# A transformer layer on eight cores: deeper lookahead in the projection stage, and K and V of four heads spread between attention steps

**Profiler page.** How to read it: one execution, slowest core, us unless ns; L and a number is a source line. 1 busy time by engine, 2 the same in 40 slices (tenths; PEclk the granted TensorE clock), 3 DMA queues, 4 the chain that set the end, 5 groups by cost and what they waited for, 6 DMA issues and landing times.

```text
span 2453.6 us, 39589 instructions; the slowest of 8 cores (2435.3 to 2453.6 us)
## 1 busy us (share of the span) xinstructions
PE 2239.6 (91%) x15260; PEld 1180.5 (48%) x15260; DVE 863.7 (35%) x1536; ACT 1504.2 (61%) x1443; POOL 45.4 (2%) x75
## 2 busy tenths in 40 slices
PE   2688889999999999988999989799999999999996
PEld 1344445555555555544555554344444444444443
DVE  2566733333333333322244444221121122112158
ACT  2644459999999999999999983322322232222324
POOL 1000010000000000000000100000000000000000
PEclk9799999999999999999999999899999999999998
DMA  8455541011110100120454644633443334433463
GB/s 219 144 182 179 170 93 26 13 39 48 39 48 29 36 1 1 23 48 1 74 108 91 119 120 162 240 137 137 163 176 142 137 143 174 163 138 137 167 236 146
DMA packets 56519, 273.15 MB, mean 111 GB/s; under 512 B 14736, under 2 KB 14736, under 8 KB 32656
## 3 DMA queue, kind: packets, MB, share of 16 engines
q1 hardware_dynamic: 45216, 234.51, 26.5%
q0 software_dynamic: 9936, 35.69, 8.6%
q10 hardware_dynamic: 1184, 0.43, 0.1%
HBM read 276.92 MB, written 29.36 MB: 125 GB/s over the span
## 4 chain that ended last, share of the span: by engine, by line
PE 74%; DVE 8%; ACT 7%; issue 6%; DMA 5%; DVEq 0%; SPq 0%; ACTq 0%; POOL 0%
PE woP L62 35%; PE pv L512 14%; PE sc L62 9%; PE fP L62 8%; ACT ex L496 5%; PE kvP L62 3%; PE qP L62 2%; DMA wstg<-wkv 1%; PE tpP L66 1%; DVE rpF L310 1%; DMA W<-wkv 1%; DMA xresF<-x 1%; DVE rpF L313 1%; DMA wo<-wo 1%; DVE bst L253 1%
## 5 line engine op out<-in xcount | busy, mean ns | idle before, releaser
L496 ACT ACTIVATE ex<-sc,ebias 128x1024 bf16<-128x1024 f32 x1024 | 1061.0, 1188 | 74.4 <-PE sc L62 65.6
L871 ACT ACTIVATE pan<-stg 128x2048 bf16<-128x2048 f32 x128 | 234.3, 1898 | 612.7 <-PE woP L62 603.2
L512 PE MATMUL pv<-ex,VT 128*128 128x256 bf16 x4096 | 539.0, 275 | 5.6 <-DVE nsA L525 4.9
L512 PEld LDWEIGHTS pv<-ex,VT 128*128 128x128 bf16 x4096 | 360.3, 98 | 151.9 <-issue 115.7
L62 PE MATMUL sc<-QT,KT 64*128 64x256 bf16 x4096 | 336.9, 274 | 43.2 <-ACT ex L496 41.8
L62 PEld LDWEIGHTS sc<-QT,KT 64*128 64x128 bf16 x4096 | 151.6, 94 | 250.5 <-issue 234.3
L62 PE MATMUL woP<-xn2Tb,pan 128*128 128x512 bf16 x1024 | 233.1, 381 | 7.0 <-DVE hidb L1017 5.7
L62 PE MATMUL woP<-xn2Ta,pan 128*128 128x512 bf16 x1024 | 233.2, 381 | 6.6 <-DVE hida L1017 5.5
L62 PE MATMUL woP<-pan,hidb 128*128 128x512 bf16 x1024 | 223.5, 379 | 0.0
L62 PE MATMUL woP<-pan,hida 128*128 128x512 bf16 x1024 | 223.5, 379 | 0.0
L525 DVE COPY nsA<-pv 128x512 f32<-128x512 f32 x64 | 44.1, 690 | 388.3 <-PE pv L512 388.3
(11 more groups left out here) (104 smaller groups left out, 1558.6 us busy)
## 6 DMA issues: line engine op xcount, KB each, us to landing
stg<-upw SPq DMA_DIRECT2D x64, 1024.0 KB, 7.2
stg<-dnw SPq DMA_DIRECT2D x64, 1024.0 KB, 7.4
xb<-x SPq DMA_DIRECT2D x32, 1024.0 KB, 5.9
wo<-wo POOLq DMA_DIRECT2D x48, 512.0 KB, 7.7
xsp<-xnT_rg SPq DMA_DIRECT2D x24, 512.0 KB, 5.4
xnT_rl<-xsp SPq DMA_DIRECT2D x24, 512.0 KB, 3.4
out<-dacc SPq DMA_DIRECT2D x16, 512.0 KB, 2.9
wstg<-wkv SPq DMA_DIRECT2D x4, 1024.0 KB, 26.3
```

Source lines behind the costliest of these rows:

```text
L496: t_e[s] = p.s(lambda e: e.activation(ex[s % NE][:], sc[s % 3][:], AF.Exp, bias=ebias[:], scale=0.125))
L512: t_pv[s] = p.do("tensor", lambda e, o=o, r=r, c=c, first=first, last=last: e.matmul(pv[:, r * 256:(r + 1) * 256], VT[:, o:o + 128], ex[s ...
L871: t_sign[n, k] = p.s(lambda e: e.activation(pan[n % 2][:, k * 2048:(k + 1) * 2048], stg[sl][:], AF.Sign))
```

**Timings so far.**

- median time of 3 runs: 2464.87 us (lowest 2456.34)
- profiled execution, its own time: 2455.18 us
- its span, slowest core: 2453.6 us
- PE (TensorE matmul) busy: 2239.6 us, 91%
- ACT (ScalarE) busy: 1504.2 us, 61%
- DVE (VectorE) busy: 863.7 us, 35%
- mean granted TensorE clock: 0.975 to 0.982 by core

**Reference program.**

```python
# 32 query heads, 8 K/V heads, head size 64; FFN hidden size 8192
h = layernorm(x)
q, k, v = rope(h @ wq), rope(h @ wk), h @ wv
attn = softmax(q @ k.T / 8) @ v            # 4 query heads per K/V head
x = x + layernorm(attn @ wo)
h = layernorm(x)
out = relu(h @ sign(up_weight).T * up_scale) @ sign(down_weight).T * down_scale * output_scale
x = x + layernorm(out)
```

**Patch.** The first stage gets four buffers for x in place of two, and its steps are taken apart: statistics are issued four tiles ahead, normalization three, the transpose two. The loads of wq move from the start into the loop, and the tables for RoPE of tiles 8 on move to another queue. K and V of heads 4-5 and of heads 6-7 become two fills of 32 tiles each, with matmuls of 256 columns in place of 512, two tiles to a PSUM bank; the bank is copied to SBUF at once and RoPE, the copy of V and the transposes read the copy. The stored tiles are reloaded once for each of the two fills. Q tiles go in pairs. The order of the fills is new, the credit per step is 1.13 up to step 768 and 1.25 after it (capped at 4.0) in place of 1.75 (capped at 2.5), and the output projection may start on the heads that are done. At the start of the FFN the last LayerNorm is issued in pieces between matmuls, and the scaling of the down scales moves to the third panel. The host arranges the weights of K and V for the two fills.

```diff
@@ -136,10 +137,10 @@
         aoT = [at(f"aoT{i}", Z + 128 + 16 * i, 16 * 512, BF16) for i in range(2)]
         QT = [[at(f"QT{h}{i}", Z + 160 + 8 * h + 4 * i, 4 * 512, BF16) for i in range(2)] for h in range(2)]
 
-        wstg = [at(f"wstg{i}", Z + kb, 2048, F32) for i, kb in enumerate((56, 64, 72, 184))]
+        wstg = [at(f"wstg{i}", Z + kb, 2048, F32) for i, kb in enumerate((184, 68, 160, 168))]
         wkv0 = at("wkv0", Z + 112, 16 * 512, BF16)
         wq0 = [at(f"wq0_{i}", Z + 128 + 16 * i, 16 * 512, BF16) for i in range(2)]
-        xb = [at(f"xb{i}", Z + 16 + 8 * i, 2048, F32) for i in range(2)]
...
@@ -245,19 +246,33 @@
...
 
-        def front(t):
+        t_ag = [None] * NT
...
             if t >= NT:
                 return
             b = t % 2
             p.wait("vector", t_x[t], bst_free[b])
             t_st = [p.v(lambda e, k=k: e.bn_stats(bst[b][:, k * 6:k * 6 + 6],
-                                                  xb[b][:, k * 512:(k + 1) * 512])) for k in range(4)]
-            ln_scalars(b, t_st)
+                                                  xb[t % 4][:, k * 512:(k + 1) * 512])) for k in range(4)]
+            p.wait("vector", *t_st)
+            t_ag[t] = p.v(lambda e: e.bn_aggr(mv[b][:, 0:2], bst[b][:]))
+            p.wait("vector", t_ag[t])
+            t_ng[t] = p.v(lambda e: e.tensor_scalar(mv[b][:, 5:6], mv[b][:, 0:1], -1.0, None, ALU.mult))
+
+        def norm(t):
+
+            if t >= NT:
+                return
+            b = t % 2
+            ln_rstd(b, t_ag[t], t_ng[t])
             p.wait("scalar", t_x[t], xn_free[b])
-            t_xn[t] = p.s(lambda e: e.activation(xn[b][:], xb[b][:], AF.Identity,
+            t_xn[t] = p.s(lambda e: e.activation(xn[b][:], xb[t % 4][:], AF.Identity,
                                                  bias=mv[b][:, 4:5], scale=mv[b][:, 3:4]))
             bst_free[b] = t_xn[t]
-            xb_free[b] = t_xn[t]
+            xb_free[t % 4] = t_xn[t]
 
         tp_free = [None, None]
         t_ev = [None] * NT
...
+            p.wait("gpsimd", cs_free[t % 4])
+            t_csr[t] = p.dma("gpsimd", cs_rg[t % 4][:], csn[t * 128:(t + 1) * 128, :], "cs%d" % (t % 4))
 
         def k_flip(t):
             kS_free[t % 2], kt_free[0] = flip(kS[t % 2], 256, kt_dst(0, t), t_rk[t], ktP, kt_free[0])
-            t_kt[0] = kt_free[0]
+            t_kt[0] = t_kt[1] = kt_free[0]
...
@@ -401,39 +416,54 @@
             qS_free[i % 2], qt_free[0] = flip(qS[i % 2], 512, qt_dst(i // 8, i % 8), t_rq0[i], qtP, qt_free[0])
...
-            load_cs(t)
-        t_wq0 = []
-        for b in range(2):
+        t_wq0 = [None, None]
+
+        def load_wq0(b, after):
+            p.wait("gpsimd", after)
             for k in range(4):
-                tok = p.dma("gpsimd", wq0[b][:, k * 2048:(k + 1) * 2048],
-                            wq[b * 128:(b + 1) * 128, k * 2048:(k + 1) * 2048], "wql")
-            t_wq0.append(tok)
-            if b == 0:
-                p.wait("gpsimd", tok)
-        front(0)
+                t_wq0[b] = p.dma("gpsimd", wq0[b][:, k * 2048:(k + 1) * 2048],
+                                 wq[b * 128:(b + 1) * 128, k * 2048:(k + 1) * 2048], "wql")
+
+        t_w0 = [None] * 4
+        stats(0)
+        norm(0)
+        turn(0)
+        t_w0[0] = xb_free[2] = cast_w(0, l_w[0], "vector")
         load_x(2)
-        turn(0)
-        t_w0 = [cast_w(k, l_w[k], ("vector", "scalar")[k % 2]) for k in range(4)]
-        front(1)
+        t_w0[1] = xb_free[3] = cast_w(1, l_w[1], "scalar")
         load_x(3)
-        qi = 0
+        load_x(4)
+        stats(1)
+        norm(1)
+        turn(1)
+        t_w0[2] = cast_w(2, l_w[2], "vector")
+        t_w0[3] = cast_w(3, l_w[3], "scalar")
+        load_x(5)
+        stats(2)
+        norm(2)
+        load_x(6)
+        stats(3)
+        qi = q_flipped = 0
         for t in range(NT):
-            front(t + 2)
-            load_x(t + 4)
-            if t == 0:
-                kv_mm(0)
-                turn(1)
-            else:
-                turn(t + 1)
-                kv_mm(t)
-            spill(t + 1)
+            kv_mm(t)
+            norm(t + 3)
+            load_x(t + 7)
+            turn(t + 2)
+            spill(t + 2)
+            if t == 1:
+                load_wq0(0, t_xn[3])
+                for c in range(8, 12):
+                    load_cs(c)
             if t >= 1:
                 k_flip(t - 1)
-            if qi >= 1:
+            if qi > q_flipped:
                 q0_flip(qi - 1)
+                q_flipped = qi
             kv_out(t)
+            stats(t + 4)
             load_cs(t + 4 if t >= 8 else 0)
+            if t == 8:
+                load_wq0(1, t_kv[8])
             if t >= 8 and qi < 16 and t % 3 != 2:
                 q0_mm(qi)
...
@@ -478,7 +508,7 @@
                     p.wait("tensor", t_qt[pp, t])
             if s >= 3:
                 p.wait("tensor", t_e[s - 3])
-                p.wait("tensor", t_kt[pp // 2], t_vt[pp // 2])
+                p.wait("tensor", t_kt[pp], t_vt[pp])
             q_ = QT[hf][pp % 2]
             for c in range(2):
                 for r in range(2):
...
@@ -571,101 +603,156 @@
...
+        kvF_free = [None]
+        rl_used = [None]
+
+        def out_of_psum(tk):
+
+            p.wait("vector", tk, kvF_free[0])
+            f_free[0] = p.v(lambda e: e.tensor_copy(kvF[:], fP[:]))
+
+        def flip8(dst, t_src):
+
+            p.wait("tensor", t_src, f_free[0])
+            t_f = None
+            for j in range(8):
+                t_f = p.tr(fT[:, j * 128:(j + 1) * 128], kqF[:, j * 128:(j + 1) * 128], id_bf[:], sig=(j == 7))
+                if j % 4 == 3:
+                    yield 1
+            kqF_free[0] = t_f
+            p.wait("vector", t_f)
+            f_free[0] = p.v(lambda e: e.tensor_copy(dst, fT[:, 0:1024].rearrange("p (a j c) -> p a j c", j=4, c=128)))
+            yield from until(vec_busy(1.2))
+
+        def q_pair(b, t0, buf, w_sb):
+
             tk = None
...
+            for i in range(2):
+                t = t0 + i
+                p.wait("tensor", f_free[0])
+                for ic in range(16):
+                    p.wait("tensor", t_wl[buf][ic // 4])
+                    tk = p.mm(fP[:], xnT_own[:, ic * 1024 + t * 128: ic * 1024 + t * 128 + 128],
+                              w_sb[:, ic * 512:(ic + 1) * 512], ic == 0, ic == 15, sig=(ic == 15))
+                    yield 1
+                out_of_psum(tk)
+                at_ = vec_busy(0.8)
+                for h in range(2):
+                    t_b, t_r = rope((kvF, h * 256), 256, cs_own, t * 96, kqF, kqF_free[0], rpF, f_free[0], t_cso,
+                                    i * 512 + h * 256)
+                kvF_free[0] = t_b
+                vec_busy(2.6)
+                yield from until(at_ if i == 0 else vec[0])
+            yield from until(256 * (t0 // 4) + 128 * (b - 1))
+            p.wait("vector", qt_used[t0 // 4, b - 2])
+            yield from flip8(bass.AP(QT[t0 // 4][b % 2], (t0 % 4) * 128, [[4 * 512, 128], [128, 2], [512, 4], [1, 128]]),
+                             t_r)
+            t_qt[b, t0] = t_qt[b, t0 + 1] = f_free[0]
+            q_last[0] = tk
+
+        q_last = [None]
+        t_rl = {}
+        t_cf = {}
+        rl_free = [None, None]
+        cf_free = [None] * 4
+
+        def reload(r):
+
+            if r >= 48:
+                return
+            t = 8 + r % 24
+            p.wait("sync", rl_free[r % 2], t_xs[t])
+            t_rl[r] = p.dma("sync", xnT_rl[r % 2][:], xsp[(t - 8) * 128:(t - 7) * 128, :], "rl%d" % (r % 2))
+            p.wait("sync", cf_free[r % 4])
+            t_cf[r] = p.dma("sync", cs_f[r % 4][:], csn[t * 128:(t + 1) * 128, :], "cf%d" % (r % 4))
+
+        def kv_fill(g, order, n_rl):
+
+
+            pp = 2 + g
+            todo = None
+            tk = None
+            for t0 in order:
+                p.wait("tensor", f_free[0])
+                for i in range(2):
+                    t = t0 + i
+                    r = n_rl + i
+                    if t >= 8:
+                        p.wait("tensor", t_rl[r])
+                    for ic in range(16):
+                        p.wait("tensor", t_wl["wb"][2 * g + ic // 8])
+                        lhs = (xnT_own[:, ic * 1024 + t * 128: ic * 1024 + t * 128 + 128] if t < 8
+                               else xnT_rl[r % 2][:, ic * 128:(ic + 1) * 128])
+                        w0 = g * 4096 + ic * 256
+                        tk = p.do("tensor", lambda e, lhs=lhs, i=i, ic=ic, w0=w0: e.matmul(
+                            fP[:, i * 256:(i + 1) * 256], lhs, W2[:, w0:w0 + 256],
+                            start=ic == 0 and i == 0, stop=ic == 15, skip_group_check=True),
+                            "t" if ic == 15 else None)
+                        yield 0.5
+                    if t >= 8:
+                        rl_free[r % 2] = rl_used[0] = tk
+                        if i == 0:
+                            reload(r + 2)
```

(205 more changed lines are left out.)

**Predicted.** Attention was taken as limited by TensorE and ScalarE in turn, the first stage by hand-overs with no engine full. Terms 50 + 25 + 15 + 10 = 100 us off 2465 gave a forecast of 2363 us, between 2315 and 2425.

**Outcome.** Change in run time: -6.6%.

The median of four runs is 2303.31 us, against 2467.5 us of four runs before. The ratio is 0.9336, with a 95% interval of 0.9263 to 0.9409: faster by 5.9 to 7.4%. The three others after took 2293.96, 2295.91 and 2310.72 us. The last of them is the profiled execution, with a span of 2309.2 us on core 7.

A forecast was written before the change was run, and what follows sets the result against it.

The forecast's parts named there:

- the three places: Where the gain was expected: attention 50 us, first stage 25 plus 15 us, the FFN's start 10 us.
- 25 for lookahead: First stage: lookahead covers hand-over gaps within a tile, two thirds of 9 us in 60 over some 240 us.
- 15 for the start: First stage's start: moving wq loads, which compete while the chain waits 36.7 us for K/V weights, 12.6 for x, wins 15 us.
- the window that stood for the whole stage: First stage, 338 us: typical 60 us window, TensorE busy 51, VectorE 38, ScalarE 31, DMA 0.54; no engine full.
- The rival, that DMA traffic takes no more: First stage's DMA, at 187 GB/s, takes no more; with longer filled steps, about 2480 us; no separate chance given.
- Attention: forecast 50 us: Attention, 1126 us: even fills, 1.1 to 1.2 matmuls a step, give 1.05 us a step, 1075 us for 1,024.
- The feared price of the narrow matmuls: Attention, rival's other part: 256-column matmuls, twice the weight loads and an extra PSUM copy lengthen filled steps; about 2480 us.
- The FFN's start: forecast 10 us: FFN's start: a wait of 10.6 us for the down scales leaves the path, counted as 10 us.

**Why the prediction missed: the first stage gave twice what it was priced at.**

**The main cause.** The forecast was 2363 us, between 2315 and 2425; the time is 2303.31 us. The direction and the three places were right, but the first stage was priced at 40 us (25 for lookahead, 15 for the start) and gave 88.4 us on core 0; put alone into the kernel before, the new first stage took it from 2457 to 2365 us. It is the largest part of the gain, and the order in which work is issued makes most of it: the kernel before with four x buffers and its old order took 0.9976 of its time, while the whole change, with the new order but only two buffers, took 0.9429 of it, against 0.9336 with four.

**Where the term failed.** The step was: in a typical window of 60 us TensorE is 51 us busy, so 9 us are gaps, of which two thirds are won over 240 us, 25 us. It is the term that failed: three things in it were off. Core 0, up to tile 8 and from tile 8 to 31, first before and then after (start and end, length, busy us with instructions of PE, PEld, DVE, ACT and POOL, then granted clock, DMA share and GB/s):

```profile
43.00:116.40 73.40, 46.19 (x270) 25.88 (x273) 38.77 (x93) 40.62 (x54) 0.48 (x1) 0.84 0.54 150
116.40:328.80 212.40, 178.09 (x1090) 94.51 (x1109) 134.95 (x307) 104.61 (x131) 0.00 (x0) 0.93 0.48 166
```

```profile
43.00:76.60 33.60, 29.61 (x226) 16.39 (x225) 27.00 (x66) 27.86 (x37) 2.24 (x5) 1.00 1.01 256
76.60:240.30 163.70, 160.92 (x1083) 86.32 (x1081) 133.76 (x305) 104.31 (x132) 12.87 (x24) 1.00 0.75 218
```

First, the gaps. In tiles 8 to 31 TensorE idled 34.3 us before (212.4 less 178.09), close to the 36 us that the step counted, and 2.8 us after. So nearly all of the gaps went, 31.5 us, not two thirds.

Second, busy time isn't work done. The same tiles kept TensorE busy for 178.09 us before and for 160.92 after: another 17.2 us, for which the step had no term. In the kernel before, the same matmuls took longer after each gap. The groups of TensorE's instructions on core 0 between 116.4 and 328.8 us before, then between 76.6 and 240.3 us after (tiles 8 to 31; busy us and mean ns of one, idle time ahead of them and what ended it):

```profile
L62 PE MATMUL kvP<-wkv,xnT_rg 128*128 128x512 bf16 x368 | 92.9, 406 | 1.2 <-issue 0.4
...
L66 PE MATMUL tpP<-id_bf,xn 128*128 128x128 bf16 x354 | 30.7, 244 | 32.9 <-ACT xnT_rg L288 32.9
```

```profile
L62 PE MATMUL kvP<-wkv,xnT_rg 128*128 128x512 bf16 x384 | 86.8, 379 | 0.0
...
L66 PE MATMUL tpP<-id_bf,xn 128*128 128x128 bf16 x353 | 23.9, 219 | 2.8 <-ACT xnT_rg L303 2.8
```

A transpose cost 87 ns of busy time before (30.7 / 354) and 68 after, a matmul of K and V 252 ns and 226. Over the whole stage, 496 transposes at 91 in place of 69 ns, 384 matmuls at 252 in place of 226 and 112 of the first tiles at 287 in place of 227 make about 28 us, by this estimate, that counted as busy and were lost to a lower clock: the granted clock was 0.84 from 43 to 116.4 us and 0.93 after that, and it is 1.00 with the lookahead. The timeline of core 0 before shows one of the longer hand-overs (start, length, instruction, count, and in brackets the idle time ahead and what ended it):

```profile
140.29 0.69 DVE L310 TENSOR_TENSOR rpS<-qP,cs_own 128x512 f32<-128x512 f32 x1 [1.57 <-PE qP L62]
...
140.79 0.61 PE L66 MATMUL tpP<-id_bf,xn 128*128 128x128 bf16 x8 [0.23 <-ACT xnT_rg L288]
...
142.29 2.47 DVE L253 BATCH_NORM_STATS2 bst<-xb 128x6 f32<-128x512 f32 x4
...
145.22 0.29 ACT L240 ACTIVATE mv<-mv,epsb 128x1 f32<-128x1 f32 x1 [4.57 <-DVE mv L233]
...
146.40 2.10 ACT L257 ACTIVATE xn<-xb,mv 128x2048 bf16<-128x2048 f32 x1
...
148.40 1.91 ACT L288 COPY xnT_rg<-tpP 128x1024 bf16<-128x1024 bf16 x2
...
149.54 1.93 PE L66 MATMUL tpP<-id_bf,xn 128*128 128x128 bf16 x16 [4.35 <-ACT xnT_rg L288]
...
151.26 5.39 PE L62 MATMUL kvP<-wkv,xnT_rg 128*128 128x512 bf16 x15
...
160.28 1.06 PE L66 MATMUL tpP<-id_bf,xn 128*128 128x128 bf16 x16
...
161.17 3.62 PE L62 MATMUL kvP<-wkv,xnT_rg 128*128 128x512 bf16 x15
```

It is a ring. TensorE's Q is followed on VectorE by its RoPE; the statistics of the next tile stand behind that; ScalarE's normalization waits for them, and the copy of the transposes, which TensorE waits for, stands behind the normalization in ScalarE's queue: the transposes end at 141.4 us, and their copy starts at 148.4. TensorE idles 4.35 us, and its next 16 transposes take 1.93 us and 15 matmuls 5.39 us, where they take 1.06 and 3.62 us without a gap before them. The clock in windows before the gap, after it, and at the next tile:

```profile
140.00:144.00 4.00, 3.71 (x29) 2.13 (x29) 3.61 (x6) 0.65 (x1) 0.00 (x0) 1.00 0.88 332
...
149.50:155.00 5.50, 5.46 (x26) 2.96 (x27) 0.78 (x3) 5.10 (x7) 0.00 (x0) 0.51 0.92 305
160.30:165.00 4.70, 4.65 (x39) 2.81 (x39) 4.28 (x7) 0.00 (x0) 0.00 (x0) 1.00 0.07 25
```

With statistics and normalization issued tiles ahead, TensorE finds its copies ready: from tile 8 to 31 it waits 2.8 us for them in place of 32.9. More buffers alone don't open the ring: in that stretch of the kernel before, no engine waits for x, nor for the tables of RoPE, whose loads the change moved to another queue. The Trainium skill says in "TensorE: Matmul & The Clock Gate", Part 1: The HAM clock gate, that the array runs at half its clock by default and that activity releases the throttle to 2.4 GHz. The trace agrees: the same instructions are slower after idle time, at a clock of 0.51 in place of 1.00, and 0.84 and 0.93 are means of stretches at both levels. The Trainium skill also says in "Perfetto Trace Analysis", Identifying the Most-Contended Engine, that a busy share of matmuls is no good measure of TensorE's headroom; the trace agrees, since in tiles 8 to 31 TensorE's busy share rose by 17% (84 to 98%) and the pace of the same work by 30% (212.4 to 163.7 us).

Third, the stretch before tile 8. The 15 us for the loads of wq were right: with them put back at the program's start, tile 8 began 15 us later (91.7 against 76.6 us) and the time was 2309.5 us. But tile 8 began 39.8 us earlier in all (116.4 to 76.6 us). The other 25 us had no term: the window that stood for the whole stage lay behind tile 8, and from 43 us up to there TensorE was busy only 46.19 of 73.4 us. The 39.8, 31.5 and 17.2 us together are, to 0.1, the stage's 88.4.

The rival, that DMA traffic takes no more, didn't hold: on core 0 the stage moved 267 GB/s between 60 and 120 us, at a DMA share of 1.00, where it had moved 149. The DMA engines had no time left in that window, though, and the chain has a wait of 21.9 us for x from 90 us on.

**Attention: forecast 50 us, measured 54.8 on core 0.** The step was that filled steps are TensorE's (1.07 to 1.11 us), unfilled ones ScalarE's (1.00), and that spreading the fills evenly gives 1.05 us a step. The mechanism held: 1,024 steps took 1068.6 us, 1.04 each, and with the old credit put back alone, attention took 1122.7 us, as before (1123.4), and the kernel 2351.06 us. So the even spread is necessary for the whole of the attention gain; 256-column matmuls, two tiles to a bank and the copy shorten attention by nothing without it. That the average came so close is partly luck, since neither part of attention ran at 1.05: the first 768 steps took about 790 us, 1.03 each, with 60 exps in 60 us where the narrow fills run, and the last 256, with the output projection between them, about 280 us, 1.09 each (before, 836 and 288 us). The feared price of the narrow matmuls didn't show either: at the old credit 56 exps pass in a filled window, as many as before, with 163 fill matmuls of 256 columns (611 less 8 for each of 56 steps) in place of about 70 of 512. That the narrow fills make the even pace possible, because only half of the late K and V is due when the second block begins, is argued from the order of the steps and not shown; with the old fills a pace of 1.3 per step left the second block without its first Q tile, and no other was tried.

**The FFN's start: forecast 10 us, measured 14.7.** The wait of 10.6 us for the down scales is gone from the chain, but the term mistook it for a gap on TensorE. On core 0 before, TensorE had other matmuls for over half of that wait and idled 6.2 us for it, and it idled 5.5 us more for a result that VectorE gave only after the steps of the last LayerNorm:

```profile
1539.88 9.12 PE L62 MATMUL woP<-xn2Ta,pan 128*128 128x512 bf16 x31 [5.47 <-DVE hida L1017]
...
1564.42 8.80 PE L62 MATMUL woP<-xn2Tb,pan 128*128 128x512 bf16 x32 [6.15 <-DVE hidb L1017]
```

Both gaps are gone after; the remaining 3 us or so weren't taken apart.

**What to carry to other kernels.**

When no engine is full, follow one hand-over through every engine's queue and look at what stands ahead of the item that is waited for. An order of issue in which each item's input is an iteration old opened this ring, and two more buffers without it bought nothing. Price gaps by the time that the same instructions take at a granted clock of 1.00, not by busy time: a stretch of 212.4 us in which TensorE was busy for 178 went through in 163.7. And price the start of a stage from its own windows. Background work between the steps of a pipeline belongs at an even rate, just under what the other engine leaves free.

**What wasn't expected of the hardware.**

In the profiled execution after, cores 6 and 7 were granted 0.81 of the clock from about 40 to 230 us, while cores 4 and 5 of the same die had 1.00 at the same work; 16 matmuls of K and V took 4.20 us on core 7 and 3.45 on core 0, and attention began at 271 to 273 us in place of 245 to 249. In the profiled executions of the same first stage put alone into the kernel before, and of the changed kernel with the loads of wq at the start, the mean clock over the span was 0.99 on all cores. What grants one pair of cores the lower clock isn't settled here.
